# Four linked changes in a recurrent scan and its neighbours: state parts read in place, gate products side by side, softmax denominators summed on GpSimd first

**Profile.** The page is one execution under the profiler, slowest core; times in us unless marked ns, Lnnn a source line. Parts: engine busy times, 40 slices in busy tenths (PEclk is TensorE's granted clock), DMA queues, the critical chain, the costliest instruction groups (busy, mean ns, idle before and its releaser), DMA issues.

```text
span 1718.5 us, 32351 instructions
## 1 busy us (share of the span) xinstructions
PE 1617.2 (94%) x14092; PEld 1055.5 (61%) x14092; DVE 802.5 (47%) x1768; ACT 663.4 (39%) x1322; POOL 163.6 (10%) x350
## 2 busy tenths in 40 slices
PE   7998899999999999999999999999889998989998
PEld 6655456666655566555677765544666766665565
DVE  1567757666642256211233322235676766652132
ACT  2455446655454342112333312234332323343333
POOL 1333300101000000000000000000121211100000
PEclk8999999999999999999999999998899999999999
DMA  4211000000000010000100000000000000001021
GB/s 146 94 45 43 12 26 2 1 2 2 2 26 0 0 75 1 20 1 0 74 2 1 2 25 0 0 7 1 26 2 2 2 2 2 2 16 58 0 85 57
DMA packets 19197, 37.13 MB, mean 22 GB/s; under 512 B 2000, under 2 KB 17136, under 8 KB 17776
## 3 DMA queue, kind: packets, MB, share of 16 engines
q1 hardware_dynamic: 19056, 35.07, 6.1%
HBM read 33.43 MB, written 1.64 MB: 20 GB/s over the span
## 4 chain that ended last, share of the span: by engine, by line
PE 81%; DVE 12%; ACT 4%; issue 1%; DMA 0%; SPq 0%; DVEq 0%; ACTq 0%
PE psum L400 38%; PE psum L717 10%; PE psum L538 8%; PE psum L445 7%; PE psum L513 6%; DVE maxima L1315 2%; PE psum L483 2%; PE psum L808 2%; PE psum L510 2%; ACT probs L1006 2%; PE psum L805 2%; DVE denoms L1353 1%; PE psum L836 1%; PE psum L849 1%; DVE q_then_o L1358 1%
## 5 line engine op out<-in xcount | busy, mean ns | idle before, releaser
L1315 DVE TENSOR_REDUCE maxima<-psum 100x2 f32<-100x722 f32 (+3 forms) x332 | 243.2, 756 | 126.6 <-PE psum L483 108.2
L400 PE MATMUL psum<-x_resid,weights 128*128 128x400 f32 x832 | 292.8, 502 | 3.9 <-ACT probs L1006 1.6
L1006 ACT ACTIVATE probs<-psum 128x800 f32<-128x800 f32 (+3 forms) x240 | 171.5, 747 | 154.5 <-PE psum L513 152.6
L400 PEld LDWEIGHTS psum<-x_resid,weights 128*128 128x128 f32 x832 | 155.7, 190 | 120.1 <-issue 4.2
L717 PE MATMUL psum<-weights 128*128 128x400 f32 x512 | 175.0, 499 | 0.7 <-DVE maxima L1315 0.7
L400 PE MATMUL psum<-weights,ctx_t 128*128 128x256 f32 (+1 forms) x576 | 159.1, 400 | 1.5 <-ACT weights L927 0.7
L445 PE MATMUL psum<-ctx_t,weights 128*128 128x361 f32 x384 | 144.2, 502 | 1.1 <-DVE weights L1539 0.8
L717 PEld LDWEIGHTS psum<-weights 128*128 128x128 f32 x512 | 97.2, 190 | 75.1 <-DVE maxima L1315 0.8
L510 PE MATMUL psum<-max_rows,ones_bf 32*128 32x200 bf16 (+7 forms) x1152 | 129.3, 232 | 9.6 <-ACT probs L1006 5.6
L977 ACT ACTIVATE values<-psum 128x256 f32<-128x256 f32 (+2 forms) x176 | 67.5, 383 | 160.6 <-PE psum L400 115.8
L400 PEld LDWEIGHTS psum<-weights,ctx_t 128*128 128x128 f32 (+1 forms) x576 | 99.3, 186 | 38.6 <-issue 7.9
(11 more groups left out here) (145 smaller groups left out, 2268.9 us busy)
## 6 DMA issues: line engine op xcount, KB each, us to landing
weights<-in_w SPq DMA_DIRECT2D x2, 3072.0 KB, 9.6
staged<-in_ctx SPq DMA_DIRECT2D x32, 128.0 KB, 2.2
values<-in_ctx SPq DMA_DIRECT2D x32, 128.0 KB, 2.1
weights<-in_w SPq DMA_DIRECT2D x3, 1024.0 KB, 4.9
weights<-in_src SPq DMA_DIRECT2D x1, 2368.0 KB, 13.0
weights<-in_w SPq DMA_DIRECT2D x1, 2048.0 KB, 7.9
weights<-in_tw SPq DMA_DIRECT2D x2, 1024.0 KB, 4.9
staged<-in_ctx SPq DMA_DIRECT2D x16, 105.0 KB, 2.1
```

The costliest lines, as they stand in the source:

```text
L400: i = nc.tensor.matmul(PS[0:rows, bk, 0:n], lhs, rhs, start=k == 0, stop=k == len(terms) - 1)
L1006: nc.scalar.activation(PT[0:kn, k % PROBS_KEPT, :, 0:n], PS[0:kn, bk:bk + 2, 0:n], ACT.Exp).then_inc(act_results, mark("act", f"{t} p{b} { ...
L1315: nc.vector.reduce_max(top, src, AX).then_inc(dve_results, mark("dve", f"{t} m{b} {j}"))
```

**Starting point.**

| what | value |
| --- | --- |
| time, median of 3 runs | 1725.55 us (1725.09 to 1731.96) |
| the profiled execution's own time, and its span | 1720.26 us, 1718.5 us |
| TensorE busy / mean granted clock over the span | 1617.2 us (94%) / 0.966 |
| VectorE, ScalarE, GpSimd busy | 802.5 (47%), 663.4 (39%), 163.6 us (10%) |
| stretch 1160 to 1220 us (the gates stage): TensorE, VectorE, ScalarE busy; granted clock | 54.56, 32.03, 26.39 us; 0.78 |
| stretch 1220 to 1480 us (12 of the 16 batches of c2): TensorE, VectorE, ScalarE, GpSimd busy; granted clock | 234.18, 176.64, 91.77, 50.38 us; 0.94 |
| chain that ended last | TensorE 81%, VectorE 12%, ScalarE 4% of the span |
| matmul instructions of L538 (all attentions) | on values 3328, busy 115.3 us; on ones 1280 |
| a GpSimd product of 128 x 200 f32 (L1744) | 537 ns |

**Task.**

```python
def _mha(x, ctx, wq, wk, wv, wo):                      # layer 1, cross-attention: 4 heads of 64
    scores = jnp.einsum('bqhd,bkhd->bhqk', q, k) / jnp.sqrt(64)
    attn = jax.nn.softmax(scores, axis=-1)
    out = jnp.einsum('bhqk,bkhd->bqhd', attn, v).reshape(b, s, d)
    return out @ wo
...
x_norm = _rms(x, norm1_scale)                          # layer 2
q, k, v, z = x_norm @ Wq + bq, x_norm @ Wk + bk, x_norm @ Wv + bv, x_norm @ Wz + bz
gamma_base = sigmoid(gelu(z @ Wg1 + bg1) @ Wg2 + bg2)
gamma_mod = sigmoid(gelu(k @ Wgc1 + bgc1) @ Wgc2 + bgc2)
gamma = jnp.clip(gamma_base * gamma_mod, 1e-06, 1.0 - 1e-06)
def step(h_prev, zt_gt):                               # 100 steps, one after the other
    z_t, g_t = zt_gt
    gate = jax.nn.sigmoid(z_t @ Wgz + bgz + h_prev @ Wgh + bgh)
    h_tilde = (1.0 - gate) * h_prev + gate * z_t
    h_t = h_tilde + g_t * h_prev
    return (h_t, h_t)
# beside it: attention of q over the context, 8 heads of 32
combined = h_seq + mem_out + v * 0.1
```

**Patch.**

- The state is kept as f32 and split by truncation: the bf16 part is the upper half of each f32 number, read in place with a stride, and the remainders are f32 differences. Five VectorE instructions behind the gate become four; a copy of each state into the sequence is made by ScalarE.
- The product that adds the gate input is one of 96 columns instead of two of 48, and is issued ahead of the wait for the state's last part.
- 13 states to two batches instead of 14.
- In c1 and c2 GpSimd adds the probabilities of the three key chunks (token a), and TensorE multiplies the sum by ones once instead of three times.
- In gates the products ga and gb share a bank, one in columns 0 to 63 of the array and one in 64 to 127, with one gelu for both; gA and gB then take their inputs from partitions 0 to 63 and 64 to 127.

```diff
@@ the order of the units in two attention stages @@
-    "c1": "V0 P0 P1 T0 R0 R1 V1 K0 n F T1 K1 V2 F X",
-    "c2": "S T0 D R0 m0 m1 F S P0 D T1 m2 R1 S P1 m3 T2 D V0 m4 S m5 D F R2 R3 n0 T3 S K0 V1 m6 D m7 S F n1 D K1 X S V2 D n2",
+    "c1": "V0 P0 P1 T0 R0 R1 V1 K0 n a0 F a1 T1 K1 V2 F X",
+    "c2": "S T0 D R0 m0 m1 F S P0 D T1 m2 R1 S P1 m3 T2 D V0 m4 S a0 m5 D F R2 R3 n0 T3 S a1 K0 V1 m6 D m7 S a2 F n1 D K1 X s a3 V2 d n2",
...
-def tokens(t):
-    return [(x[0], int(x[1:]) if x[1:] else 0) for x in ORDER[t].split()]
+def tokens(t, b):
+    return [(x[0].upper() if x[0] in "sd" else x[0], int(x[1:]) if x[1:] else 0) for x in ORDER[t].split() if b % 2 or x[0] not in "sd"]
...
-        SC = sb("scan_state", [P, 9, DC * B])
-        HP = sb("h_parts", [P, DC, 3, B], BF16)
+        SC = sb("scan_state", [P, 7, DC * B])
+        HP = sb("h_parts", [P, DC, 3, B])
...
+        DS = {"c1": STG[:, 0:800].rearrange("p (r i c q) -> p r i c q", r=2, i=2, c=DC),
+              "c2": STG[:, 0:800].rearrange("p (r i c q) -> p r i c q", r=1, i=4, c=DC)}
+        GH = PR[:, 0:1600].rearrange("p (g n) -> p g n", g=NG)
...
-        GA, GU, HR, XG, HC, *PAIRS = (SC[:, i, :].rearrange("p (c b) -> p c b", c=DC) for i in range(9))
+        GA, GU, XG, *PAIRS = (SC[:, i, :].rearrange("p (c b) -> p c b", c=DC) for i in range(7))
         ZH, HG = PAIRS[:2], PAIRS[2:]
+
+        HC = HP[:, :, 0, :]
+        HB = HP[:, :, :, :].rearrange("p c r b -> p (c r b)").bitcast(BF16).rearrange("p (c r b u) -> p c r b u", c=DC, r=3, u=2)[:, :, :, :, 1]
...
@@ pe_values @@
+            if t in DS:
+                if due(f"{t} ds{b}"):
+                    pe.wait_ge(pool_results, at(f"{t} ds{b}"))
             bk = held.take(pe, f"{t} o{b}", f"{t} on{b}") if c == 0 else book.banks[f"{t} o{b}"]
             for part in range(2):
                 e = part if a["e"] == 2 else 0
                 o = (2 * c + e) * S if a["e"] == 2 else (DC * part + c) * S
+                if part and t in DS:
+                    for i in range(a["tiles"]):
+                        mm = nc.tensor.matmul(PS[tile_rows(t, i), bk, o:o + S], ones_of(t, P), DS[t][:, b % DS[t].shape[1], i, c, :], start=True, stop=True)
+                    continue
...
@@ pe_gates @@
-                pe_products(pe, flow, f"gb{g}", f"gb{g} out", [(w("k2", k, 0, 64, 64), XN[g][:, k, :]) for k in range(DC)], rows=64)
...
-                pe_products(pe, flow, f"ga{g}", f"ga{g} out", [(w("wg1", k, 0, 64, 64), seq("zs")[:, k, cols(g)]) for k in range(DC)], rows=64)
+                bk = flow.take(pe, f"ga{g}", f"ga{g} out")
+                for k in range(DC):
+                    nc.tensor.matmul(PS[0:64, bk, 0:N], w("wg1", k, 0, 64, 64), seq("zs")[:, k, cols(g)], start=k == 0, stop=k == DC - 1)
+                    i = nc.tensor.matmul(PS[64:P, bk, 0:N], w("k2", k, 0, 64, 64), XN[g][:, k, :], start=k == 0, stop=k == DC - 1)
+                i.then_inc(products_ready, mark("pe", f"ga{g}"))
...
-                    for name, ww, k in (("gA", "wg2", 0), ("gB", "gc2", 1)):
-                        pe_products(pe, flow, f"{name}{g} {m}", f"{name}{g} {m} out", [(w(ww, 0, m * P, (m + 1) * P, rows=64), GH[0:64, g, k, :])])
+                    for name, ww, rows in (("gA", "wg2", slice(0, 64)), ("gB", "gc2", slice(64, P))):
+                        bk = flow.take(pe, f"{name}{g} {m}", f"{name}{g} {m} out")
+                        nc.tensor.matmul(PS[:, bk, 0:N], WT[rows, WAT[ww] + m * P:WAT[ww] + (m + 1) * P], GH[rows, g, :],
+                                         start=True, stop=True).then_inc(products_ready, mark("pe", f"{name}{g} {m}"))
...
@@ pe_steps @@
+                if t:
+                    if due(f"sum{t - 1}"):
+                        pe.wait_ge(dve_results, at(f"sum{t - 1}"))
+                given = GZP[:, :, :, :].rearrange("p c r (b t) -> p (c r) b t", b=B)[:, :, :, t]
+                nc.tensor.matmul(PS[:, SCAN_BANK, 0:DC * 3 * B], IDB[:, :], given, start=True, stop=False)
                 if due(f"hp{t}"):
                     pe.wait_ge(dve_results, at(f"hp{t}"))
                 for m in range(DC):
                     to = PS[:, SCAN_BANK, m * 3 * B:(m + 1) * 3 * B]
-                    given = GZP[:, m].rearrange("p r (b t) -> p r b t", b=B)[:, :, :, t]
-                    nc.tensor.matmul(to, IDB[:, :], given, start=True, stop=False)
                     for k in range(DC):
                         for part in range(3):
-                            i = nc.tensor.matmul(to, WP[:, part, k, m * P:(m + 1) * P], HP[:, k, :, :], start=False, stop=k == DC - 1 and part == 2)
+                            i = nc.tensor.matmul(to, WP[:, part, k, m * P:(m + 1) * P], HB[:, k, :, :], start=False, stop=m == k == DC - 1 and part == 2)
...
@@ act_gates, act_steps @@
-                act_evac(act, f"gb{g}", GH[0:64, g, 1, :], rows=64, func=ACT.Gelu_apprx_tanh, bias=vec("d_k2", rows=64))
             for g in range(NG):
-                act_evac(act, f"ga{g}", GH[0:64, g, 0, :], rows=64, func=ACT.Gelu_apprx_tanh, bias=vec("bg1", rows=64))
+                act_evac(act, f"ga{g}", GH[:, g, :], func=ACT.Gelu_apprx_tanh, bias=vec("d_gates"))
...
+        def act_state(act, t):
+            if due(f"h{t}"):
+                act.wait_ge(dve_results, at(f"h{t}"))
+            nc.scalar.activation(steps("zs", t), HC, ACT.Copy).then_inc(act_results, mark("act", f"hs{t}"))
+
         def act_steps(act):
             for t in range(S):
+                if t:
+                    act_state(act, t - 1)
                 if due(f"sum{t}"):
                     act.wait_ge(dve_results, at(f"sum{t}"))
                 nc.scalar.activation(GA, XG, ACT.Tanh, scale=0.5).then_inc(act_results, mark("act", f"gate{t}"))
+                if t == S - 1:
+                    act_state(act, t)
...
@@ dve_steps @@
-                nc.vector.scalar_tensor_tensor(HP[:, :, 0, :], GU, 0.5, HG[t % 2], ALU.mult, ALU.add).then_inc(dve_results, mark("dve", f"hp{t + 1} 0"))
-                nc.vector.scalar_tensor_tensor(new, GU, 0.5, HG[t % 2], ALU.mult, ALU.add).then_inc(dve_results, mark("dve", f"h{t}"))
-                if due(f"h{t}"):
-                    dve.wait_ge(dve_results, at(f"h{t}"))
-                nc.vector.tensor_tensor(HP[:, :, 1, :], new, HP[:, :, 0, :], ALU.subtract).then_inc(dve_results, mark("dve", f"hp{t + 1} 1"))
-                nc.vector.tensor_tensor(HR, new, HP[:, :, 0, :], ALU.subtract).then_inc(dve_results, mark("dve", f"hr{t}"))
-                if due(f"hr{t}"):
-                    dve.wait_ge(dve_results, at(f"hr{t}"))
-                nc.vector.tensor_tensor(HP[:, :, 2, :], HR, HP[:, :, 1, :], ALU.subtract).then_inc(dve_results, mark("dve", f"hp{t + 1}"))
+                if t:
+                    if due(f"hs{t - 1}"):
+                        dve.wait_ge(act_results, at(f"hs{t - 1}"))
+                nc.vector.scalar_tensor_tensor(HC, GU, 0.5, HG[t % 2], ALU.mult, ALU.add).then_inc(dve_results, mark("dve", f"h{t}"))
+                for part in range(1, 3):
+                    of = f"h{t}" if part == 1 else f"hr{t}"
+                    if due(of):
+                        dve.wait_ge(dve_results, at(of))
+                    nc.vector.tensor_tensor(HP[:, :, part, :], HP[:, :, part - 1, :], HB[:, :, part - 1, :], ALU.subtract).then_inc(
+                        dve_results, mark("dve", f"hr{t}" if part == 1 else f"hp{t + 1}"))
...
@@ GpSimd @@
+        def pool_sum(pool, t, b, r):
+
+            if due(f"{t} p{b} {r}"):
+                pool.wait_ge(act_results, at(f"{t} p{b} {r}"))
+            kept = DS[t].shape[1]
+            i0, of = ATT[t]["rounds"][r]
+            kn = ATT[t]["keys"][of[0][1]][1]
+            probs = PT[0:kn, ROUND_AT[t, b, r] % PROBS_KEPT, :, 0:len(of) * S]
+            to = DS[t][0:kn, b % kept, i0:i0 + 2, :, :]
+            if len(of) > DC:
+                if b >= kept:
+                    if due(f"{t} o{b - kept} 1"):
+                        pool.wait_ge(products_ready, at(f"{t} o{b - kept} 1"))
+                parts = probs.rearrange("p i (c k q) -> p i c k q", c=DC, k=2)
+                nc.gpsimd.tensor_tensor(to, parts[:, :, :, 0, :], parts[:, :, :, 1, :], ALU.add).then_inc(pool_results, mark("pool", f"{t} ds{b} {r}"))
+                return
+            whole = f"{t} ds{b} {r - ATT[t]['tiles'] // 2}"
+            if due(whole):
+                pool.wait_ge(pool_results, at(whole))
+            parts = probs.rearrange("p i (c q) -> p i c q", c=DC)
+            nc.gpsimd.tensor_tensor(to, to, parts, ALU.add).then_inc(pool_results, mark("pool", f"{t} ds{b} {r}"))
+            mark_same(f"{t} ds{b}", f"{t} ds{b} {r}")
...
-                nc.gpsimd.tensor_tensor(ZH[t % 2], steps("zs", t), h, ALU.subtract).then_inc(pool_results, mark("pool", f"zh{t}"))
-                nc.gpsimd.tensor_tensor(HG[t % 2], steps("gms", t), h, ALU.mult).then_inc(pool_results, mark("pool", f"hg{t}"))
```

(42 more changed lines are left out.)

**Forecast.** TensorE was taken to bound all three stages, in c2 also the chain of states. Gains of 13 + 13 + 10 + 17 = 53 us, taken as 49 for new waits, gave 1677 us, range 1660 to 1698 us.

**After the run.** New time over old: 0.9722, so faster.

The kernel after takes 1679.33 us (median of 3 runs, 1679.17 to 1680.14), against 1725.55 us before: ratio 0.9722, 95% interval 0.9687 to 0.9757, so 2.8% faster.

The account below looks back on a forecast made before the run.

Parts of the forecast that it names:

- new waits: Whole kernel: waits created by the change may keep some of the 53 us sum, so 49 us was taken.
- States: Chain of states in c2: shorter chain and a product ahead of the wait gain 13 us, less TensorE work 4 us.
- The 4 us of TensorE's work: Recurrence in c2: about 0.04 us less TensorE work for each state, 4 us.
- Denominators in c1: Products on ones in c1: half as many as c2, on two array tiles instead of four, estimated the same, 13 us.
- Denominators in c2: Products on ones in c2: 48 a batch lose two thirds, 0.84 us a batch, 13 us in 16 batches.
- The rival of the forecast: c2: sums delay GpSimd's products for states, 64 us return, about 1737 us; chance of slower by over 0.5% 0.03.
- Gates stage: Gates: overlapping gA and gB saves 8 us, pairing 64-column products 6 us; 10 us together after ScalarE's hold-back.
- this loss: Gates stage: ScalarE's evacuations hold back some of the 8 us and 6 us gains, leaving 10 us.

**Why the prediction came out right, and which of its terms did not.**

The main cause of the measured gain is the recurrence (the shorter steps, 13 states to two batches, and a later start of the normalisation behind c2). Put alone on the kernel before, it took the time from 1725.24 to 1686.39 us, 38.9 us of the 51.5 us that the whole change gained on the same chip (to 1673.74 us); of the 34.5 us between the two profiled spans, 34.3 us lie in c2. Adding the sums in c1 and the paired gate products gave 16.3 us more (1670.06 us). Adding the sums in c2 as well gave nothing (1673.74 us).

The forecast of 1677 us was made of four terms that add up to 53 us, less 4 us for new waits. The total held by luck: one term came out 22 us too small, the other three together 20 us too large.

**States: forecast 17 us, measured 38.9 us.** The forecast counted half of a wait of 28 us as gained (13 us; half is 14 us) and 4 us of TensorE's work. The mechanism of the first part, a shorter chain and so a shorter wait, was right. The steps from the sum to the last part of a state became 0.3 us shorter. VectorE's part of one state, before:
```profile
1511.84 0.26 DVE L1628 TENSOR_REDUCE scan_state<-psum 128x32 f32<-128x96 f32 x1 [0.46 <-PE psum L808]
...
1513.42 0.22 DVE L1645 TENSOR_TENSOR h_parts<-scan_state,h_parts 128x32 bf16<-128x32 f32 x1
```
and after, where the last two instructions stand in one row:
```profile
1479.90 0.26 DVE L1655 TENSOR_REDUCE scan_state<-psum 128x32 f32<-128x96 f32 x1 [0.57 <-PE psum L828]
...
1480.98 0.42 DVE L1672 TENSOR_TENSOR h_parts<-h_parts 128x32 f32<-128x32 f32 x2
```
From the start of the sum to the end of the last row it is 1.80 us before and 1.50 us after. The size was off for two reasons. TensorE's wait for the state fell from 27.2 us to 5.5 us with the recurrence alone, not by half. And the forecast priced a wait at its own length, while the clock rose beside it: in c2 idle time fell by 19.8 us (35.3 to 15.4 us), and the busy time for nearly the same work fell by 14.5 us (299.6 to 285.1 us), as the granted clock rose from 0.92 to 0.96. These 34.3 us are what the profiles show; the rest of the 38.9 us is mostly that the execution profiled before was 5 us quicker than its median. The 4 us of TensorE's work did not show: from a state's first product to the next work behind its products it is 0.57 us in the median, before and with the recurrence alone (states with a wait in between left out).

What the clock does to the same work shows in the gates stage of the kernel after. Eight products of 400 columns took 1.61 us at a granted clock of 1.00, and 3.04 us at 0.50:
```profile
1160.08 1.61 PE L801 MATMUL psum<-probs,weights 64*128 64x400 f32 x8
...
1167.35 3.04 PE L801 MATMUL psum<-probs,weights 64*128 64x400 f32 x8 [1.85 <-DVE maxima L1343]
```
So a mean between the two is a share of the time at half speed. A mean of 0.92 is 0.16 of the time at half speed, and half of that is lost. By this estimate the clock cost 27 us in c2 before (0.08 of 334.8 us) and 12 us with the recurrence alone (0.04 of 300.5 us), a difference that agrees with the 14.5 us. The Trainium skill, page "TensorE: Matmul & The Clock Gate", section "What's actually happening", gives the two levels as 2.4 GHz and 1.2 GHz and says "the default state is throttled, and activity releases the throttle"; the trace agrees in that the clock rose where TensorE's waits went. That the waits are what had held it down is argued from this, not tried by itself.

Which part of the recurrence did most was not tried one by one, but the runs bound it. With the sums in both stages, c2 took 360.9 us on the old recurrence. It took 338.2 us with 13 states to two batches and the later normalisation behind it, and 311.7 us with the new steps as well (the clock was 0.80, 0.84 and 0.89; the last two kernels also have the paired gate products ahead of c2). So neither is the whole. Going back to seven states a batch in the finished kernel (0.9716, 0.9655 to 0.9776) could not be told from leaving them at 13 to two.

**Denominators in c1: forecast 13 us, measured 10.2 us.** In every kernel with the sums c1 took 174.2 us, in every one without 184.4 or 184.5 us. The mechanism was right: the clock is 1.00 there and TensorE hardly idle. The size was not: half as many products, on two tiles instead of four, were assumed to cost as much as those of c2 and cost a little less.

**Denominators in c2: forecast 13 us, measured none; this is the step that failed.** The work did leave TensorE (0.29 us to the next start instead of 0.63 us), and GpSimd hid the sums as forecast. But the argument "TensorE is busy, so what is taken from it is gained" assumed a constant clock. With the products taken away the mean clock in c2 was 0.89, with them 0.95 (a loss of 34 and of 15 us, by the same estimate as above), and the kernel without sums in c2 was not slower (ratio to the kernel before 0.9677, against 0.9702 with them). Single profiles vary: over seven kernels with the new steps, c2 took 302.9 to 322.9 us at 0.88 to 0.92 without these products, and 300.5 to 308.7 us at 0.93 to 0.96 with them. On the old recurrence it was worse: the sums in c1 and c2 alone made the kernel 0.5% slower, although c1 gained its 10.2 us, since c2 ran at 0.80 instead of 0.92. Doing the products again without need, beside the sums, brought the clock back to 0.94 and the ratio to 0.9653. That test was made on the new recurrence only. The rival of the forecast, that the sums would hold up the states through GpSimd (1737 us), is refuted by that same kernel: it makes every sum, waits for them, and is among the fastest.

**Gates stage: forecast 10 us, measured about 6 us.** Both pairs of products overlap: the 32 instructions of one pair were busy for 9.3 us instead of 15.9 us. TensorE's busy time from f2 to the first state fell by 13.3 us (79.4 to 66.2 us), but the stretch only by 5.6 us, for idle time grew from 5.6 to 13.2 us: TensorE waits for banks that ScalarE and VectorE empty, the longest 4.8 us, in two waits, until VectorE had read the maxima of a bank of scores. The page "TensorEngine Tiling (Array Packing)" of the Trainium skill, section "PSUM Bottleneck", warns of this: emptying PSUM can become the limit once tiles have sped up TensorE; the trace agrees, with these waits. The forecast had named this loss and made it too small. The 16.3 us that c1's sums and the gates gave together, less c1's 10.2 us, leave 6 us, which agrees with the 5.6 us. Taking the pairing out of the finished kernel showed no loss (0.9668 against 0.9702 and 0.9722, intervals overlapping), since c2 behind it ran at another clock (0.92 instead of 0.89); whether pairing, by its idle time ahead of c2, also lowers the clock there stays open.

What stays open too is why the clock falls without the small products. TensorE was busy for 96.3% of the stretch from the first to the last state both with the products taken away, at a clock of 0.91, and with them done beside the sums, at 0.96. Nor do waits explain it all. In the kernel after, 1264 to 1284 us, TensorE was busy for 19.84 of 20 us at a clock of 0.77:
```profile
1264.00:1284.00 20.00, 19.84 (x205) 14.89 (x206) 11.44 (x39) 7.67 (x22) 7.47 (x17) 0.77 0.01 2
```

**What to carry to other kernels.**

Before pricing work taken off TensorE, look at the granted clock of that stretch: at 1.00, with TensorE hardly idle, it is time gained (c1); where the clock already wavers (c2 at 0.92), removing small products can cost as much in clock as they took or more, and removing waits can give back more than their length (here c2 became 34 us shorter for 20 us less idle time). Judge each part of a combined change on its own, with the clock of the stretch beside the time; here the versions that keep the products on ones in c2 are at least as fast as the one that took them away.

**What the runs showed of the hardware.**

Products that nothing needed made the kernel no slower, if anything faster (0.9653 of the kernel before, interval 0.9635 to 0.9672, against 0.9702 and 0.9722 in the two timings without them): 496 more matmul instructions in c2 by the trace, and the mean clock there went from 0.89 to 0.94.

VectorE was once held up while GpSimd worked on its sums. Timeline at the end of c2 after:
```profile
1483.62 2.01 POOL L1804 TENSOR_TENSOR staged<-probs 128x400 f32<-128x400 f32 x2 [2.10 <-PE psum L545]
...
1483.73 1.96 DVE L1672 TENSOR_TENSOR h_parts<-h_parts 128x32 f32<-128x32 f32 x2
```
The two subtractions that take 0.42 us elsewhere take 1.96 us, and GpSimd's two sums last their usual 1.03 us each. The Trainium skill, page "SBUF — State Buffer", section "SBUF: two separate sides", calls the port pair that the two engines share an exclusive lock, which the engine that starts first holds for its whole instruction; for VectorE this covers an instruction with two inputs in SBUF against a GpSimd instruction that reads SBUF. Both are so here, and the trace agrees: GpSimd started first, at 1483.62 us, and VectorE's two subtractions ended together with its two sums. Over all states of c2 it costs little: VectorE's first instruction behind the gate took 205 ns in the mean, against 183 ns in the kernel with the recurrence alone.
